# A recommendation tower on one core: the gram's trip through DRAM in fewer DMAs over two queues, the result stored as a row

**Profile.** The page is one execution under the profiler, slowest core; times in us unless marked ns, Lnnn a source line. Parts: engine busy times, 40 slices in busy tenths (PEclk is TensorE's granted clock), DMA queues, the critical chain, the costliest instruction groups (busy, mean ns, idle before and its releaser), DMA issues.

```text
span 131.0 us, 3545 instructions
## 1 busy us (share of the span) xinstructions
PE 106.5 (81%) x1536; PEld 90.7 (69%) x1536; DVE 73.0 (56%) x131; ACT 56.0 (43%) x80; POOL 61.0 (47%) x60
## 2 busy tenths in 40 slices
PE   5999988999999999999999992899918972299100
PEld 5987767877888899978888891787917961299000
DVE  0599999899998859963953352133721353001200
ACT  4487689897929579732425220131100350001000
POOL 2378987887877878877878775000000000000000
PEclk9999999999999999999999999689997799856855
DMA  2976998897395899821235345100231003210000
GB/s 64 328 296 180 400 342 306 304 315 270 96 320 220 245 344 264 247 59 49 64 69 146 86 92 138 39 8 0 32 75 42 5 0 63 62 24 0 0 0 0
DMA packets 9202, 18.32 MB, mean 140 GB/s; under 512 B 2814, under 2 KB 4986, under 8 KB 9115
## 3 DMA queue, kind: packets, MB, share of 16 engines
q1 hardware_dynamic: 7378, 14.43, 35.6%
q0 software_dynamic: 1664, 3.41, 9.2%
q10 hardware_dynamic: 144, 0.26, 0.8%
HBM read 16.93 MB, written 1.16 MB: 138 GB/s over the span
## 4 chain that ended last, share of the span: by engine, by line
PE 31%; POOL 28%; DMA 21%; issue 9%; DVE 4%; SPq 0%; DVEq 0%
POOL rows L300 28%; PE picked_ps L406 11%; PE gram_ps L377 8%; DMA gram_dram<-gram 7%; PE picked_ps L313 6%; DMA pairs<-gram_dram 6%; DMA rows<-tbl,ids_sb 5%; PE picked_ps L421 3%; DMA ids_sb<-ids 3%; DVE gram L547 2%; PE picked_ps L394 2%; PE transposed_ps L361 1%; DVE feat L541 1%; DVE table L565 1%; DVE table L567 1%
## 5 line engine op out<-in xcount | busy, mean ns | idle before, releaser
L300 POOL DMA_INDIRECT rows<-tbl,ids_sb x52 | 60.1, 1156 | 19.2 <-issue 15.5
L313 PE MATMUL picked_ps<-onehot_dve,table_hi 128*128 128x512 f32 (+1 forms) x123 | 41.8, 363 | 1.1 <-DVE onehot_dve L523 1.1
L313 PE MATMUL picked_ps<-onehot_dve,table_lo 128*128 128x512 f32 (+1 forms) x123 | 39.4, 343 | 0.0
L523 DVE TENSOR_SCALAR onehot_dve<-wanted,row_small 128x512 fp32r<-128x512 int32 (+1 forms) x63 | 31.0, 551 | 8.1 <-DMA wanted<-pick_ids 4.8
L313 PEld LDWEIGHTS picked_ps<-onehot_dve,table_hi 128*128 128x128 f32 x123 | 23.5, 192 | 5.4 <-ACT feat L657 1.3
L406 PE MATMUL picked_ps<-pairs,w_pairs_sb 117*128 117x128 f32 x96 | 17.6, 351 | 10.7 <-DMA pairs<-gram_dram 10.7
L313 PEld LDWEIGHTS picked_ps<-onehot_dve,table_lo 128*128 128x128 f32 x123 | 23.1, 188 | 2.9
L406 PEld LDWEIGHTS picked_ps<-pairs,w_pairs_sb 117*128 117x128 f32 x96 | 15.9, 255 | 11.6 <-issue 8.5
L668 ACT COPY gram<-gram_ps 27x432 f32<-27x432 f32 x16 | 8.1, 509 | 35.8 <-PE gram_ps L377 35.7
L547 DVE COPY gram<-gram_ps 27x432 f32<-27x432 f32 x16 | 9.7, 608 | 14.7 <-PE gram_ps L377 14.5
L528 DVE TENSOR_TENSOR table_lo<-table,table_hi 128x1024 fp32r<-128x1024 f32 (+2 forms) x14 | 16.3, 1178 | 0.5 <-ACT table_hi L619 0.3
(11 more groups left out here) (31 smaller groups left out, 68.2 us busy)
## 6 DMA issues: line engine op xcount, KB each, us to landing
table<-pick_tables SPq DMA_DIRECT2D x10, 512.0 KB, 6.4
wanted<-pick_ids SPq DMA_DIRECT2D x5, 512.0 KB, 6.3
table<-pick_tables SPq DMA_DIRECT2D x2, 640.0 KB, 6.9
rows<-tbl,ids_sb POOLq DMA_INDIRECT x52, 5.2
w_pairs_sb<-w_pairs SPq DMA_DIRECT2D x1, 702.0 KB
pairs<-gram_dram SPq DMA_DIRECT2D x12, 58.5 KB
table<-pick_tables SPq DMA_DIRECT2D x2, 256.0 KB, 4.4
wanted<-pick_ids SPq DMA_DIRECT2D x2, 256.0 KB, 5.5
```

The costliest lines, as they stand in the source:

```text
L300: pool.indirect_dma_start(rows[t % (TILES - 1)][:, f, :], None, tables[f], bass.IndirectOffsetOnAxis(ap=ids_sb[:, t, f:f + 1], axis=0)).th ...
L313: last = nc.tensor.matmul(picked_ps[p % 2][:, a, 0:width], part[g % 2][:, a * n + c, :], onehot[:, a, 0:width], start=c == 0 and part is t ...
L523: dve.tensor_scalar(onehot_dve[m % DVE_RING][:, 0:n, 0:width], wanted[i][:, 0:n, samples], row_numbers(g)[:, c:c + 1], None, ALU.is_equal) ...
```

**Timings so far.**

| what | before |
|---|---|
| time, median of 3 (range) | 132.82 us (132.79 to 134.79) |
| the profiled execution, its own time | 133.25 us |
| its span | 131.0 us |
| TensorE matmuls, busy | 106.5 us (81%) |
| VectorE, ScalarE, GpSimd, busy | 73.0, 56.0, 61.0 us |
| DMA, mean rate | 140 GB/s |

**Computes.**

```python
e = jnp.stack([tbl_0[ids[:, 0]], ..., tbl_25[ids[:, 25]]], axis=1)     # (512, 26, 128)
combined = jnp.concatenate([dense[:, None, :], e], axis=1)             # (512, 27, 128)
gram = jnp.einsum('bfd,bgd->bfg', combined, combined)
z = jnp.concatenate([dense, gram[:, iu, ju]], axis=1)                  # iu < ju: 351 pairs
h = jnp.concatenate([z, dense], axis=1)                                # (512, 607)
h = jnp.maximum(h @ W_top1 + b_top1, 0.0)                              # 512 units
h = jnp.maximum(h @ W_top2 + b_top2, 0.0)                              # 256 units
y = h @ W_top3                                                         # (512, 1)
```

**Change tried.**

- The gram of a tile goes to DRAM in three writes (it was five), into one tensor per tile that holds 27 rows of 27 + 13 entries, and comes back in three reads.
- The last tile is cut into two portions of 64 samples, one for each block of its gram. Both have a trip and layers 1 and 2 of their own; SyncE issues two writes and two reads of each, ScalarE one write and one read. The samples are numbered so that a block holds 64 neighbours.
- y's columns are turned into rows by TensorE transposes, copied by ScalarE, and stored in one DMA of 512 elements.
- The order of TensorE's work is another: gram pieces come in pairs between the picks, transposes later, layer 1 on pairs at other places.
- The ids come from an array with one run of 52 numbers per partition (it was 512 runs of 13).

The core of the diff; the rest is the same renaming of tile `t` to portion `m` in the helpers, and the order of the evacuations:

```diff
@@ -82,8 +82,12 @@
     assert pick_tables.shape[0] == sum(table_rows(NP - 1))
-    gram_dram = [[nc.dram_tensor(f"gram_dram{t}_{c}", (FC, NW, P), F32, kind="Internal").ap() for c in range(KC)]
-                 for t in range(TILES)]
+    portions = [(t, 0, P) for t in range(TILES - 1)] + [(TILES - 1, half * P // 2, P // 2) for half in range(2)]
+    PORTIONS = len(portions)
+    LAST_PORTION = PORTIONS - 1
+    PR = NF + ND
+    gram_dram = [nc.dram_tensor(f"gram_dram{t}", (NF, PR, P), F32, kind="Internal").ap() for t in range(TILES)]
...
@@ -205,8 +221,36 @@
         def gram_copy(t, k, j):
             source = gram_ps[k][QUAD * j:QUAD * j + NF, 0:RUN * NF].rearrange("f (r g) -> f g r", g=NF)
-            first = QUAD * j + RUN * k
+            first = RUN * (QUADS * k + j)
             return gram[QUAD * t:QUAD * t + NF, :, first:first + RUN], source
+        def gram_block(m, rows_f, columns, drawn):
+            t, first, width = portions[m]
+            return (gram_dram[t][rows_f, drawn, first:first + width],
+                    gram[QUAD * t + rows_f.start:QUAD * t + rows_f.stop, columns, first:first + width])
+        def write_first_rows(engine, m):
+            columns = slice(1, FC + ND)
+            engine.dma_start(*gram_block(m, slice(0, FC), columns, columns)).then_inc(first_rows_written[m], 16)
+        def write_other_rows(engine, m):
+            columns = slice(FC + 1, NF)
+            engine.dma_start(*gram_block(m, slice(FC, NF), columns, columns)).then_inc(other_rows_written[m], 16)
+        def write_turned_columns(engine, m):
+            engine.dma_start(*gram_block(m, slice(NF - ND, NF), slice(0, ND), slice(NF, PR))).then_inc(other_rows_written[m], 16)
+        def read_pairs(engine, m, c):
+            if c == 0:
+                engine.wait_ge(first_rows_written[m], 16)
+            else:
+                engine.wait_ge(other_rows_written[m], 32)
+            t, first, width = portions[m]
+            src = bass.AP(tensor=gram_dram[t].tensor, offset=gram_dram[t].offset + (FC * c * (PR + 1) + 1) * P + first,
+                          ap=[[(PR + 1) * P, FC], [P, ND], [1, width]])
+            engine.dma_start(pairs[t][:, c, first:first + width], src).then_inc(pairs_read[m][c], 16)
         block = ctx.enter_context(nc.Block())
...
@@ -268,18 +296,27 @@
             sp.wait_ge(lo_made, hi_count(NP - 1))
             sp.dma_start(b2_rows, b2.to_broadcast([P, H2])).then_inc(tower_loaded, 16)
             sp.dma_start(w3_rows, w3.to_broadcast([P, H2])).then_inc(tower_loaded, 16)
-            for t in range(TILES):
-                sp.wait_ge(gram_copied_act, BLOCKS * (t + 1))
-                sp.wait_ge(gram_copied_dve, BLOCKS * (t + 1))
+            for m in range(TILES - 1):
+                sp.wait_ge(gram_copied_act, BLOCKS * (m + 1))
+                sp.wait_ge(gram_copied_dve, BLOCKS * (m + 1))
+                write_first_rows(sp, m)
+                write_other_rows(sp, m)
+                write_turned_columns(sp, m)
                 for c in range(KC):
-                    write_gram(t, c)
-                for c in range(KC):
-                    read_pairs(t, c)
-            for t in range(TILES):
-                sp.wait_ge(y_made, t + 1)
-                sp.dma_start(out[:, t * P:(t + 1) * P].rearrange("o p -> p o"), y_columns[:, t:t + 1]).then_inc(out_written, 16)
-            sp.wait_ge(out_written, 16 * TILES)
+                    read_pairs(sp, m, c)
+            for m in range(TILES - 1, PORTIONS):
+                sp.wait_ge(gram_copied_act, BLOCKS * (TILES - 1) + m - TILES + 2)
+                sp.wait_ge(gram_copied_dve, BLOCKS * (TILES - 1) + m - TILES + 2)
+                write_first_rows(sp, m)
+                write_other_rows(sp, m)
+            for m in range(TILES - 1, PORTIONS):
+                read_pairs(sp, m, 0)
+                read_pairs(sp, m, 1)
+            sp.wait_ge(y_copied, 2)
+            sp.dma_start(out, y_row).then_inc(out_written, 16)
+            sp.wait_ge(out_written, 16)
         @block.gpsimd
         def _(pool):
...
+            def layer1_dense(m):
+                t, first, width = portions[m]
...
+                if m == LAST_PORTION:
+                    pe.wait_ge(gram_copied_act, BLOCKS * TILES)
+                    pe.wait_ge(gram_copied_dve, BLOCKS * TILES)
...
+            def layer2(m, first=0, end=N1):
+                width = portions[m][2]
                 if first == 0:
...
-                        pe.wait_ge(h2_shifted_made, t - 1)
+                        pe.wait_ge(h2_shifted_made, m - 1)
                 for n in range(first, end):
-                    half, m = divmod(n, NH)
-                    pe.wait_ge(h1_made_dve if half else h1_made_act, NH * t + m + 1)
-                    last = nc.tensor.matmul(h2_ps[t % 2], h1[t % 2][:, n, :], w2_sb[:, n, :], start=n == 0, stop=n == N1 - 1)
+                    half, i = divmod(n, NH)
+                    pe.wait_ge(h1_made_dve if half else h1_made_act, NH * m + i + 1)
+                    last = nc.tensor.matmul(h2_ps[m % 2][0:width, :], h1[m % 2][:, n, 0:width], w2_sb[:, n, :],
+                                            start=n == 0, stop=n == N1 - 1)
...
+                width = portions[m][2]
+                if m == 0:
+                    wait_evacuated(pe, NQ * TILES - 1)
+                pe.wait_ge(y_made, m + 1)
+                nc.tensor.transpose(y_ps[m][:, samples_of(m)], y_columns[0:width, m:m + 1],
+                                    identity[0:width, 0:width]).then_inc(y_turned, 1)
             pe.wait_ge(identity_made, 1)
...
+            gram_piece(0, 0, 1)
...
+            gram_piece(0, 1, 1)
+            pick_next(9, 1)
+            pick_next(9, 2)
+            gram_piece(0, 1, 2)
+            gram_piece(0, 1, 3)
             transpose_quartet(2, 0)
-            for c in range(3, 7):
-                pick_next(8, c)
-                gram_piece(0, 0, c - 3)
-            pick_next(8, 7)
-            gram_piece(0, 1, 0)
-            pick_begin(9)
-            for c in range(3):
-                pick_next(9, c)
-                gram_piece(0, 1, c + 1)
-            transpose_quartet(2, 1)
-            for c in range(3, 7):
-                pick_next(9, c)
-                gram_piece(1, 0, c - 3)
+            pick_next(9, 3)
+            pick_next(9, 4)
+            gram_piece(1, 0, 0)
+            gram_piece(1, 0, 1)
+            pick_next(9, 5)
+            pick_next(9, 6)
+            gram_piece(1, 0, 2)
+            gram_piece(1, 0, 3)
             pick_next(9, 7)
+            layer1_dense(0)
             gram_piece(1, 1, 0)
-            layer1_dense(0)
             gram_piece(1, 1, 1)
             layer1_dense(1)
+            transpose_quartet(2, 1)
             gram_piece(1, 1, 2)
+            gram_piece(1, 1, 3)
+            layer1_pairs(0, 0)
             transpose_quartet(2, 2)
-            gram_piece(1, 1, 3)
-            layer1_pairs(0, 0)
+            layer1_pairs(0, 1)
             transpose_quartet(2, 3)
-            layer1_pairs(0, 1)
             layer1_pairs(0, 2)
             gram_piece(2, 0, 0)
             gram_piece(2, 0, 1)
             transpose_quartet(3, 0)
             gram_piece(2, 0, 2)
-            layer1_pairs(1, 0)
             gram_piece(2, 0, 3)
-            layer1_pairs(1, 1)
+            layer2(0, 0, 2)
             gram_piece(2, 1, 0)
-            layer1_pairs(1, 2)
             gram_piece(2, 1, 1)
-            layer2(0, 0, 2)
+            layer2(0, 2, N1)
             gram_piece(2, 1, 2)
-            layer2(0, 2, N1)
             gram_piece(2, 1, 3)
+            for c in range(KC):
+                layer1_pairs(1, c)
             transpose_quartet(3, 1)
             layer2(1)
             layer1_dense(2)
             layer1_dense(3)
             transpose_quartet(3, 2)
+            transpose_quartet(3, 3)
+            for i in range(PIECES):
+                gram_piece(3, 0, i)
             layer1_pairs(2, 0)
-            transpose_quartet(3, 3)
-            for i in range(3):
-                gram_piece(3, 0, i)
+            for i in range(PIECES):
+                gram_piece(3, 1, i)
             layer1_pairs(2, 1)
-            gram_piece(3, 0, 3)
-            gram_piece(3, 1, 0)
-            gram_piece(3, 1, 1)
             layer1_pairs(2, 2)
-            gram_piece(3, 1, 2)
-            gram_piece(3, 1, 3)
+            layer1_dense(LAST_PORTION)
             layer2(2)
             for c in range(KC):
                 layer1_pairs(3, c)
+            for m in range(3):
+                turn_y(m)
+            for c in range(KC):
+                layer1_pairs(LAST_PORTION, c)
             layer2(3)
+            layer2(LAST_PORTION)
+            turn_y(3)
+            turn_y(LAST_PORTION)
         @block.vector
         def _(dve):
...
+            copy_gram(1, 1)
             evacuate(2, 2)
-            copy_gram(1, 1)
             evacuate(2, 3)
             relu1(0)
             evacuate(3, 0)
             copy_gram(2, 0)
```

(181 more changed lines are left out.)

17 lines of the change are left out of this document (6 added, 11 removed).

**Forecast.** TensorE was taken to bound the kernel until about 79 us, then to work in bursts between DRAM trips. First write near 99 us, y at 115, span about 118, plus 2 us: 120.3 us predicted, range 116 to 126 us.

**Outcome.** Faster: a run takes 13.5% less time than it did.

| what | before | after |
|---|---|---|
| time, median of 10 runs (range) | 133.32 us (132.66 to 135.22) | 115.22 us (114.33 to 116.0) |
| ratio, 95% interval | | 0.8649 [0.861, 0.8689] |
| span of the profiled execution | 131.0 us | 113.0 us |
| matmuls, busy | 106.5 us (81%) | 103.7 us (92%) |

The time fell by 13.5%. A ratio compares undisturbed executions alone while a median takes in all of them, so the two can differ by about 1%, and the one profile further down of a kernel with filler matmuls is of a disturbed execution (134.47 us), from which only durations and the clock are read.

The account below looks back on a forecast made before the run.

Parts of the forecast that it names:

- the last gram's first write at 99 us: Start of the last gram's write to DRAM, at 108.38 us before, forecast to come near 99 us.
- from there to y 16 us: From the last gram's first write to the last y column: 14.1 us before, put at 15 to 16 us.
- from y to the end 3.2 us: After y, turning and copying at about 0.8 us and a row store at 2.4 us, against 8.5 us.
- the two waits would be filled: Tile 1's pairs go behind tile 2's gram, tile 2's behind half the last gram, giving back most of 5.7 us.
- the 5.7 us of waits: TensorE's first two waits for pairs, 3.0 us at 79 to 82 us and 2.71 us at 95.6 to 98.3 us.
- 3 us of matmuls moved behind the last gram: Two thirds of tile 2's pairs go behind the last gram, taking some 3 us of matmuls from before it.
- 1 us for fewer alternations: Before the last gram, fewer alternations in TensorE's work save perhaps 1 us.
- Behind it I expect no gain: After the last gram's first write, two queues help, but portions double the pieces to issue and layer 2 runs twice.
- some 2 us for the second layer 2: Behind the last gram, layer 2 runs twice back to back, at 2.43 us once, so some 2 us more.
- the row store: At the end, one 2 KB row should land like the quickest gather, 2.4 us, against 8.5 us for the column.
- The 0.8 us put for turning and copying: Between the last y and its store, turning and copying y were said to cost about 0.8 us.
- The ids: no gain: Ids in longer runs start gathers earlier, but TensorE hardly waits for gathers, so they were judged worth nothing.

**Why the prediction was right in direction and short in size.**

**The main cause is the order in which TensorE takes its work.** In the kernel before, TensorE came to the pairs of tile 1 and of tile 2 before their trip through DRAM had ended, and stood for 3.03 and 2.71 us. The change puts the gram of tile 2, layer 2 of tile 0 and half of the last gram ahead of them. With this order alone, in the kernel before, the time fell from 134.07 to 120.13 us (ratio 0.8934); with only its part from the gram of tile 2 on, from 134.54 to 121.16 us (ratio 0.9017). The whole change took 115.22 us against 133.32 (ratio 0.8649). The store of the result as a row is the other part: with the columns put back the kernel took 120.34 us (ratio 0.8937), so the row is worth 3.8 us by the ratios and 5.1 us by the medians.

The forecast of 120.3 us was a sum of three terms, and some 2 us from the span to the time, and each of the three was put too long: the last gram's first write at 99 us (2.2 us too late), from there to y 16 us (1.9 us too long), and from y to the end 3.2 us (1.1 us too long). The failed steps stand below.

**Right in kind, short in size: the two waits would be filled, and the last gram would be written earlier.** It was forecast from 108.4 to 99 us and came at 96.8, so 9.4 us were forecast and 11.6 measured. The sum had the 5.7 us of waits, 3 us of matmuls moved behind the last gram, and 1 us for fewer alternations. The step that failed is that it priced the waits at their length alone and put nothing for the lower clock behind the first of them. There the trace of before shows 1.74 and 1.89 us for eight matmuls on pairs that take 1.16 us at full clock, 1.3 us more, and that stretch came back too. Where the other 0.9 us came from was not separated.

**Wrong: from the first write to y.** "Behind it I expect no gain" came true, but the 16 us put for this step did not: it took 14.1 us, as in the kernel before. The forecast added some 2 us for the second layer 2 and left out two larger items. One is the clock: behind a wait of 4.98 us the kernel before took 5.46 us for 24 matmuls at 1.2 GHz; after the change 24 matmuls on half a tile took 2.86 us at 2.4 GHz. The other is that the portions run layer 1 twice as well, another 2.79 us. By the rows the step divides so: from the first write to the first matmul on pairs 5.5 us before and 3.8 after (these are the first half's pairs, written 4.2 us earlier); layer 1, one pass at the lower clock before and two at the full clock after, 5.3 and 5.75 us; layer 2 up to y 3.35 and 4.6 us. That gains and losses come to nothing in sum is luck and not a reckoning of the forecast.

That the clock is a cost of its own was shown by matmuls on the identity put into the three waits of the kernel before, with no work moved: 129.08 against 134.07 us (ratio 0.9525 [0.941, 0.9639]), and a granted clock of 1.0 around the last trip where it had been 0.76. The Trainium skill, "TensorE: Matmul & The Clock Gate", Part 1, says that the clock has two states, 1.2 and 2.4 GHz, chosen by how busy TensorE has lately been; this case agrees, with a granted share of 0.50 and 5.46 us against 1.00 and 3.13 us for the same 24 matmuls.

**Right in kind, short in size: the row store.** Turning, copying and storing were put at 3.2 us against 8.5 for the column; they took 2.1 us (y at 110.9, end at 113.0). The 0.8 us put for turning and copying rested on no row; from y to the store's issue it was 0.5 us. From its issue to the end of the span the row took 1.5 us, and not the 2.4 us of the quickest gather. With the columns put back, each landed 5.0 to 8.5 us after its issue. The Trainium skill, "DMA: Bandwidth & Descriptors", in its rules for kernel authors, says that a transfer whose last dimension is not contiguous becomes one descriptor per element; the packets counted agree, with 591 more of under 512 bytes for the 512 elements stored as columns. Row first, then columns:

```profile
DMA packets 9864, 18.52 MB, mean 164 GB/s; under 512 B 3886, under 2 KB 5707, under 8 KB 9768
DMA packets 10454, 18.52 MB, mean 156 GB/s; under 512 B 4477, under 2 KB 6298, under 8 KB 10358
```

**The ids: no gain seen, and none forecast.** The gathers start 0.9 us earlier (4.3 against 5.2 us) and TensorE had waited only 0.4 us for them in all. No run has the ids alone.

**The trip with fewer writes over two queues was not seen to be shorter.** With order, trip, portions and ids but the old store the ratio was 0.8937, with the order alone 0.8934. From a gram's first write to its own first read it was 2.8 us in the kernel before and 2.9 us with three writes, two queues and the last tile whole; the second half of the last tile took 2.6 us (96.82 to 99.37). From the first write to the first matmul on pairs it was 5.5 us before, 5.5 with the order alone and 5.6 with the new trip and a whole tile. With that whole tile the kernel took 114.0 us, less than with two portions, and y came 12.3 us after the first write instead of 14.1: the second pass of both layers costs more than the wait that it hides. The single effects of the write count and of the second queue were not separated. The reads of the first half, written at 92.66 us, stand behind the second half's writes in the order of SyncE and ScalarE and go out only from 97.3 us on; what issuing them earlier would give was not tried.

**What to carry to other kernels.**

Where an engine takes its work in a written order, look first for the waits on a long round trip and put independent work ahead of them. Price such a wait at its length plus the lower clock that the rows behind it show; where there is no work to move, even matmuls that nothing reads won 5 us here. Before halving a last piece to hide a transfer, look at what half a piece costs: here nearly as much as a whole one. A result that lies down the partitions is worth a transpose before it is stored.

**What the runs showed of the hardware that was not expected.**

Half the samples did not make a matmul shorter. The kernel after, by form, from 84 us on:

```profile
L449 PE MATMUL picked_ps<-pairs,w_pairs_sb 117*128 117x128 f32 x30 | 4.0, 282 | 0.0
...
L449 PE MATMUL picked_ps<-pairs,w_pairs_sb 117*128 117x64 f32 x24 | 2.9, 276 | 0.5 <-DMA pairs<-gram_dram 0.5
```

The first layer's 24 matmuls on a whole tile took 2.94 us at 81.67 us, on 64 samples 2.86 us; each loads the same weights of 117 by 128 for half the columns.

In the kernels with the new order TensorE stands idle for 1.1 to 1.7 us ahead of the last matmul of the last gram, with no releaser that the profile shows (1.69 us after the change, 1.35 us with the order alone); the kernel before has such a gap of 0.75 us ahead of its last 17. It lies on the path to the last trip; what it is stays open.
